# A two-layer graph network on Trainium2: ids, keys, a copy and span counts take other places in the order

**Profiler page.** The page is one execution under the profiler, slowest core; times in us unless marked ns, Lnnn a source line. Parts: engine busy times, 40 slices in busy tenths (PEclk is TensorE's granted clock), DMA queues, the critical chain, the costliest instruction groups (busy, mean ns, idle before and its releaser), DMA issues.

```text
span 5451.3 us, 120513 instructions
## 1 busy us (share of the span) xinstructions
PE 3900.8 (72%) x33107; PEld 3037.0 (56%) x33107; DVE 3303.6 (61%) x7367; ACT 2039.0 (37%) x4548; POOL 3655.4 (67%) x3908
## 2 busy tenths in 40 slices
PE   5666666666666656698778778877887775888882
PEld 4355555555555555466556556655665554666662
DVE  6999777777777777652222222222222226999996
ACT  4022222222222222353333333333333335888872
POOL 4677777777777777447777777777777774444441
PEclk8898888888888888899999999999999998999996
DMA  5233333333333332465555555555555558999998
GB/s 179 64 81 81 78 76 76 78 76 79 75 76 78 76 78 75 151 226 170 165 164 166 167 167 164 165 166 167 165 165 165 167 161 254 322 324 322 322 315 312
DMA packets 457999, 866.30 MB, mean 159 GB/s; under 512 B 122766, under 2 KB 276056, under 8 KB 457700
## 3 DMA queue, kind: packets, MB, share of 16 engines
q1 hardware_dynamic: 215031, 439.00, 26.2%
q0 software_dynamic: 177312, 379.95, 24.4%
q10 hardware_dynamic: 65620, 46.95, 2.6%
HBM read 558.92 MB, written 313.00 MB: 160 GB/s over the span
## 4 chain that ended last, share of the span: by engine, by line
POOL 45%; issue 20%; DMA 15%; DVE 7%; PE 6%; ACT 3%; POOLq 2%; SPq 1%; ACTq 0%; DVEq 0%
POOL parts L606 20%; POOL gat L588 13%; POOL rows L588 13%; DMA parts<-rows,sidx 7%; DMA rows<-parts 6%; DVE gat L1595 2%; ACT rows L1061 2%; PE ps L679 1%; PE ps L724 1%; DVE msg L1603 1%; PE ps L886 1%; PE ps L845 1%; PE ps L899 1%; POOLq L606 1%; PE ps L848 1%
## 5 line engine op out<-in xcount | busy, mean ns | idle before, releaser
L606 POOL DMA_INDIRECT parts<-rows,sidx x1664 | 1638.5, 985 | 519.1 <-issue 447.0
L768 PE MATMUL ps<-msg,to_node 128*128 128x128 f32 x3328 | 619.1, 363 | 737.1 <-DVE msg L1465 737.1
L845 PE MATMUL ps<-w_edge,gat 128*128 128x256 f32 x3328 | 1057.9, 401 | 1.0 <-ACT hot L1048 1.0
L768 PEld LDWEIGHTS ps<-msg,to_node 128*128 128x128 f32 x3328 | 572.6, 268 | 758.8 <-issue 758.8
L588 POOL DMA_INDIRECT gat<-table,sidx x832 | 793.9, 954 | 272.8 <-issue 269.1
L588 POOL DMA_INDIRECT rows<-table,sidx x832 | 791.6, 951 | 253.6 <-issue 250.2
L1061 ACT ACTIVATE rows<-ps 128x512 f32<-128x512 f32 x832 | 453.5, 600 | 1352.7 <-DMA parts<-rows,sidx 1266.0
L1553 DVE COPY rows<-srcf 128x8 f32 (+1 forms) x208 | 42.3, 204 | 1456.1 <-DMA parts<-rows,sidx 1456.1
L848 PE MATMUL ps<-hot,to_edge 128*128 128x256 bf16 x4992 | 855.7, 282 | 0.0
L1033 ACT ACTIVATE earlier<-ps,less_three 128x512 bf16<-128x512 f32 x416 | 263.0, 683 | 1202.6 <-PE ps L777 1140.4
L848 PEld LDWEIGHTS ps<-hot,to_edge 128*128 128x128 bf16 x4992 | 507.3, 102 | 291.8 <-issue 34.8
(11 more groups left out here) (235 smaller groups left out, 6927.2 us busy)
## 6 DMA issues: line engine op xcount, KB each, us to landing
rows<-parts SPq DMA_DIRECT2D x208, 1028.0 KB, 7.6
ea<-in_edge_attr SPq DMA_DIRECT2D x422, 256.0 KB
nodes_w<-table_b SPq DMA_DIRECT2D x208, 128.0 KB
parts<-rows,sidx POOLq DMA_INDIRECT x1664
nodes_w<-table_a SPq DMA_DIRECT2D x416, 64.0 KB, 5.2
gat<-table,sidx POOLq DMA_INDIRECT x832
rows<-table,sidx POOLq DMA_INDIRECT x832
x1w<-x ACTq DMA_DIRECT2D x208, 64.0 KB
```

Of the source, the lines that this page charges most:

```text
L606: nc.gpsimd.indirect_dma_start(out=parts, out_offset=bass.IndirectOffsetOnAxis(ap=sidx[:, s, j:j + 1], axis=0), in_=rows[:, s, j, :], in_o ...
L768: mmi = pe.matmul(out_ps, to_node[:, s % 2, j * P:(j + 1) * P], msg[:, s % 2, j * F:(j + 1) * F], start=(j == 0), stop=(j == J - 1))
L845: pe.matmul(z, eat[:, s % 2, j // 4, (j % 4) * P:(j % 4 + 1) * P], w_edge[:], start=True, stop=False)
```

**Starting point.**

| | us |
|---|---|
| median of three runs (5448.32 to 5451.26) | 5451.1 |
| the profiled execution | 5452.95 |
| its span in the trace | 5451.3 |
| DVE's first instruction of the histogram | 123.4 |
| POOL's 64 gathers ahead of the first edge loop | 128.7 to 213.7 |
| POOL's next gather, in the first edge loop | 233.35 |
| second table's first statistics | 2264.1 |

**Task.**

```python
h = relu(layernorm(x)); hw = h @ W.T                       # 4 heads of 32
att = leaky_relu(hw[src]·a_src + hw[dst]·a_dst)            # per edge and head
x = x + segment_sum(att * hw[src], dst)                    # first layer
h = relu(layernorm(x))
e = concat(h[src], h[dst], edge_attr)                      # first argument is row = src
m = relu(e @ W_weight + b_weight) * sigmoid(e @ W_gate + b_gate)
x = x + segment_sum(m, src)                                # second layer
```

**Patch.**

- `nodes(0)` on PE starts without the ids. The 32 transposes (`turn_ids`) stand behind the first four node tiles and ahead of `limits`; they wait until the fourth tile's outputs are taken out of PSUM. ACT's node loop has its first four steps unrolled for layer 0, and `ids_out` stands behind them.
- On DVE `group_windows` moves from ahead of the four last steps to behind the third of them. `keys` is split: the ids as integers and the first digit (`ids_of_gathers`, `key_of(0)`) behind the last step, the second digit (`key_of(1)`) behind the first eight indices.
- The digit masks (`hist_masks`) move from behind the histogram to between the last two splits of scores.
- The spans of the last loop, with PE's matmul, move from ahead of the first edge loop to behind it.
- SP issues the copies of x behind `nodes_done` and the second load of dst, no longer behind the last load of nodes.
- Before the first edge loop PE and ACT wait for one addition to `windows_known`. The wait for two stands where each engine reads the passes of the last loop.

```diff
-                if layer == 0:
-                    for k in range(LAST):
-                        sp.dma_start(last_rows(x1, k), last_rows(x, k)).then_inc(x_copied, 16)
...
                 else:
                     sp.sem_inc(ids_in, 16)
+            for k in range(LAST):
+                sp.dma_start(last_rows(x1, k), last_rows(x, k)).then_inc(x_copied, 16)
             passes = sp.value_load(passes_i[0:1, 0, 2:3], min_val=1, max_val=WINDOWS)
             with sp.Fori(0, passes) as w:
                 sp.wait_ge(pass_go[0], w + 1)
...
 
+            sp.wait_ge(windows_known, 2)
             passes2 = sp.value_load(passes_i[0:1, 1, 2:3], min_val=1, max_val=2 * WINDOWS)
...
             pool.sem_inc(all_placed, 1)
+            pool.wait_ge(windows_known, 2)
             passes2 = pool.value_load(passes_i[0:1, 1, 2:3], min_val=1, max_val=2 * WINDOWS)
...
 
-            for k, (g0, n) in enumerate(CH):
-                for s in range(2):
-                    pe.wait_ge(real_up, 2 * k + s + 1)
-                    for j in range(J):
-                        mmi = pe.transpose(ps[:, 4 * k + 2 * s + j // 4, (j % 4) * P:(j % 4) * P + n],
-                                           prep_real(k, s)[0:n, j * P:(j + 1) * P], ident[0:n, 0:n])
-                    mmi.then_inc(turned, 1)
-            pe.wait_ge(idx_up, 4 * len(CH))
-
             def node_turned(layer, t, s):
...
 
+            def turn_ids():
+                pe.wait_ge(node_out, XU + 1)
+                pe.wait_ge(node_ht, XU + 1)
+                for k, (g0, n) in enumerate(CH):
+                    for s in range(2):
+                        pe.wait_ge(real_up, 2 * k + s + 1)
+                        for j in range(J):
+                            mmi = pe.transpose(ps[:, 4 * k + 2 * s + j // 4, (j % 4) * P:(j % 4) * P + n],
+                                               prep_real(k, s)[0:n, j * P:(j + 1) * P], ident[0:n, 0:n])
+                        mmi.then_inc(turned, 1)
+                pe.wait_ge(idx_up, 4 * len(CH))
+
             def limits():
...
                     for s in range(XU):
                         node_turned(layer, s + 1, (s + 1) % XU)
                         node_products(layer, s, s)
+                    turn_ids()
                     limits()
                 with pe.Fori(0, T // XU - (1 - layer)) as i:
...
             pe.matmul(ps[:, 0, 0:1], before_3[:].rearrange("p r n -> p (r n)"), total[0:B, 1, B - 1:B], start=True,
                       stop=True).then_inc(first_ps, 1)
-            pe.wait_ge(counted_up, 1)
-            pe.matmul(ps[:, 2, 0:KH], ones[:], counted[:, 1, :], start=True, stop=True).then_inc(counted_ps, 1)
-            pe.wait_ge(windows_known, 2)
+            pe.wait_ge(windows_known, 1)
             passes = pe.value_load(passes_i[0:1, 0, 2:3], min_val=1, max_val=WINDOWS)
 
...
                 pe.wait_ge(copied0, q + 2)
                 find_places(U - 1, q - 1).then_inc(last_ps, 1)
 
+            pe.wait_ge(counted_up, 1)
+            pe.matmul(ps[:, 2, 0:KH], ones[:], counted[:, 1, :], start=True, stop=True).then_inc(counted_ps, 1)
             nodes(1)
             pe.wait_ge(a_second, 2 * T + 2)
...
                     root(layer * T + k, k)
                     if k > 0:
                         normalise(layer * T + k - 1, k - 1)
+                turned_out(layer, 0, 0)
                 if layer == 0:
+                    for s in range(XU):
+                        step(s, 0, s)
                     ids_out()
-                turned_out(layer, 0, 0)
-                with act.Fori(0, T // XU - 1) as i:
+                with act.Fori(0, T // XU - 2 + layer) as i:
                     for s in range(XU):
-                        step(XU * i + s, i, s)
+                        step(XU * (i + 1 - layer) + s, i + 1 - layer, s)
                 for s in range(XU):
                     step(T - 1 - XU + s, T // XU - 1, s, ahead=min(3, XU - s))
...
             nodes(0)
             act.wait_ge(x_copied, 16 * LAST)
             act.wait_ge(nodes_done, 1)
-            act.wait_ge(windows_known, 2)
+            act.wait_ge(windows_known, 1)
             passes = act.value_load(passes_i[0:1, 0, 2:3], min_val=1, max_val=WINDOWS)
 
...
                     link(nc.vector.tensor_copy(span[:, g0:g0 + n], ps[:, 5, k * P:k * P + n]))
                 passes_of(0, span[:, 0:G], 7)
 
-            def keys():
+            def ids_of_gathers():
                 dve.wait_ge(idx_up, 4 * len(CH))
                 link(nc.vector.tensor_copy(src_i[:, 0:G, :], srcf[:, 0:G, :]))
                 link(nc.vector.tensor_copy(src_i[:, G:G + V, :], srcf[:, 0:V, :]))
+
+            def key_of(d):
                 low = prep_low.rearrange("p (g j) -> p g j", j=J)
-                link(nc.vector.tensor_scalar(low, src_i[:, 0:G, :], 9, None, ALU.arith_shift_right))
-                link(nc.vector.tensor_copy(key[:, 0:G, 0, :], low))
-                link(nc.vector.tensor_scalar(low, src_i[:, 0:G, :], 4, B - 1, ALU.arith_shift_right, ALU.bitwise_and))
-                link(nc.vector.tensor_copy(key[:, 0:G, 1, :], low))
+                if d == 0:
+                    link(nc.vector.tensor_scalar(low, src_i[:, 0:G, :], 9, None, ALU.arith_shift_right))
+                else:
+                    link(nc.vector.tensor_scalar(low, src_i[:, 0:G, :], 4, B - 1, ALU.arith_shift_right,
+                                                 ALU.bitwise_and))
+                link(nc.vector.tensor_copy(key[:, 0:G, d, :], low))
+
+            def hist_masks():
+                link(nc.vector.tensor_copy(digit_i[:, 0:1], iota_p[:]))
+                link(nc.vector.tensor_scalar(digit_i[:, 1:2], digit_i[:, 0:1], J - 1, None, ALU.bitwise_and))
+                link(nc.vector.tensor_copy(digit[:, 2:3], digit_i[:, 1:2]))
+                link(nc.vector.tensor_scalar(digit_i[:, 1:2], digit_i[:, 0:1], 3, None, ALU.arith_shift_right))
+                link(nc.vector.tensor_copy(digit[:, 0:1], digit_i[:, 1:2]))
+                link(nc.vector.tensor_scalar(digit[:, 1:2], digit[:, 0:1], float(B // 2), None, ALU.add))
+                for h in range(2):
+                    link(nc.vector.tensor_scalar(same[:, h, :], iota_m[:].rearrange("p r n -> p (r n)"),
+                                                 digit[:, h:h + 1], None, ALU.is_equal))
+                link(nc.vector.tensor_scalar(iota_u, iota_u, digit[:, 2:3], None, ALU.is_equal))
 
             def take_stats(layer, t, i, s):
...
                 with dve.Fori(0, T // XU - 2) as i:
                     for s in range(XU):
                         step(i + 1, s)
-                if layer == 0:
-                    group_windows()
-                    keys()
                 for s in range(XU):
                     step(T // XU - 1, s, ahead=min(3, XU - s))
+                    if layer == 0 and s == XU - 2:
+                        group_windows()
                 if layer == 0:
+                    ids_of_gathers()
+                    key_of(0)
                     split_scores(T - 2, (T - 2) % XU)
+                    hist_masks()
                     split_scores(T - 1, (T - 1) % XU)
                 if layer == 1:
...
             nodes(0)
             for s in range(V):
                 next_gather(s, s)
+            key_of(1)
 
             def one_hot(s, g):
...
                 for s in range(U):
                     dve.wait_ge(hist_ps, U * i + s + 1)
                     one_hot_once(s, U * i + s).then_inc(hist_hot, 1)
-            link(nc.vector.tensor_copy(digit_i[:, 0:1], iota_p[:]))
-            link(nc.vector.tensor_scalar(digit_i[:, 1:2], digit_i[:, 0:1], J - 1, None, ALU.bitwise_and))
-            link(nc.vector.tensor_copy(digit[:, 2:3], digit_i[:, 1:2]))
-            link(nc.vector.tensor_scalar(digit_i[:, 1:2], digit_i[:, 0:1], 3, None, ALU.arith_shift_right))
-            link(nc.vector.tensor_copy(digit[:, 0:1], digit_i[:, 1:2]))
-            link(nc.vector.tensor_scalar(digit[:, 1:2], digit[:, 0:1], float(B // 2), None, ALU.add))
-            for h in range(2):
-                link(nc.vector.tensor_scalar(same[:, h, :], iota_m[:].rearrange("p r n -> p (r n)"), digit[:, h:h + 1],
-                                             None, ALU.is_equal))
-            link(nc.vector.tensor_scalar(iota_u, iota_u, digit[:, 2:3], None, ALU.is_equal))
             dve.wait_ge(hist_ps, G + U + 1)
             link(nc.vector.tensor_tensor(
...
 
-            part = B // 4
-            for r in range(4):
-                ins = nc.vector.tensor_copy(ends_of[r * B:(r + 1) * B, :],
-                                            total[r * B:(r + 1) * B, 3, r * part:(r + 1) * part])
-                ins.then_inc(prep_dve, 1)
-            step[0] += 4
...
-                                         ALU.add, ALU.min))
-            link(nc.vector.tensor_tensor(spans, spans, start_src[:, 0:2 * G], ALU.subtract))
-            passes_of(1, spans, 6)
```

(24 more changed lines are left out.)

12 lines of the change are left out of this document (1 added, 11 removed).

**Forecast.** POOL's gathers bound the first edge loop, so gains lie ahead of its restart: 7.32 + 8.49 + 1.48 + 11.85 = 29.1 us, 0 given back, from the 5451.1 us median to 5422.0 us, range 5416 to 5431.

**Outcome.** Change in run time: -0.57%.

The changed kernel takes 5423.35 us (median of 13 runs, 5416.26 to 5430.44), the kernel before 5452.11 us (median of 13): ratio 0.9943, 95% interval 0.9932 to 0.9954. The forecast was 5422.0 us, within 5416 to 5431. The profiled execution took 5423.21 us, its span is 5421.6 us.

The account below looks back on a forecast made before the run.

Parts of the forecast that it names:

- What bounds the kernel: First edge loop: POOL's gathers, 1.254 us each without a pause, set its length; moving the restart moves its end by as much.
- Part A: Kernel start: turning the ids behind the first four node tiles starts DVE's loop 7.32 us earlier, covered by 1.1 us.
- the forecast's bad case: Moved id transposes at half clock, up to twice 5.2 us: ACT ends near 46 us, the loop starts 2.3 us late.
- Part B: End of the first table, up to the histogram: moved keys, limits and copy of x save 8.49 us.
- Part C: Behind the histogram: without the digit masks there, DVE's next operation comes 1.48 us earlier.
- Part D: Spans of the last loop leave the place ahead of the first edge loop: 11.85 us gained, 0 given back behind it.
- Part E: SP's queue: the ten copies of x, now at about 121 us, are over before 176 us and cost 0.
- 1: Behind the first loop: the spans are not covered, costing 2 to 12 us, 5424 to 5434; chance 0.10.
- 2: Ahead of the histogram: the start gives 5 to 8 us less of 15.8, 5427 to 5430; chance 0.10.
- 3: POOL's gathers ahead: the copy slows their issue beyond 8.4 us of slack, POOL bounds the restart, 5427; chance 0.04.
- 4: Ahead of the first loop: ACT waits for a copy landing after 202.7 us, up to 5664; chance 0.03.
- 5: First loop: DVE starts earlier but the loop ends as before, gathers paced by something else, 5451; chance 0.02.

Follow-up runs that it names:

- masks_late: The changed kernel with the digit masks moved back behind the histogram; 5422.24 us (one run).

**Why the prediction was right.**

- **What bounds the kernel.** In every kernel the gathers ran on from the restart without a pause, at 948 to 956 ns each, and the end of the loop moved with the restart, within 3 us but for the two executions with slow gathers. Right.
- **Part A**, 7.32 us: 7.37 by the run that undoes it. The cover held by 43.29 - 42.00 = 1.3 us, forecast 1.1. The transposes took 3.07 us, not 5.2, at a granted clock of 0.97 (34 to 43 us). That clock doesn't explain the difference, as the rows give 1.00 for the first 24 of the kernel before too (16.3 to 20.4 us); a transpose of 128 rows took 0.40 us there and 0.28 here, and why stays open. So the 5.2 us had come from slow transposes, and twice that, the forecast's bad case, was more than any row bears out. That a gain beyond 7.3 was not counted was right: the eight matmuls of the limits took 2.04 us, 2.07 before.
- **Part B**, 8.49 us: 7.52 by its stage, 7.70 undone. The term is 0.8 to 1.0 us too large: in the changed kernel a wait of 0.74 us for a tile's load and one of 0.44 ahead of the histogram were not in it. The sum was right without being the whole account: it took keys and copy as one step, and the runs show that the first pays only with the second.
- **Part C**, 1.48 us: 1.22 by its stage, and with the masks' 2.28 us in part B no gain at all (masks_late).
- **Part D**, 11.85 us, none given back: 11.75 by its stage, 11.88 undone, with a margin of 0.26 us where 0.16 stood. The most exposed statement of the prediction, and it held.
- **Part E**, cost 0: right in the sum, wrong in a detail. The copy was issued at 124.37 us, not 121, because the load of one row behind the 103 rows held SP for 11.73 us. It was over at about 172 us, within the 176 given. POOL's 64 gathers took 85.3 us beside it, 84.9 before; the slack was 7.38 us, not 8.4, since they began 0.9 us later than forecast.
- **What came besides**: 0.35 and 0.34 us behind the histogram. Four matmuls took 0.63 us instead of 1.06, by the masks' move, as masks_late shows. PE had idled 1.56 us before them, where it had idled 3.06, and was granted the full 2.4 GHz instead of 1.2; the stretches of the changed kernel about the two small groups of matmuls (us, then busy us of PE, PEld, DVE, ACT, POOL, granted clock, DMA share, GB/s) show both levels, the second behind an idle 3.09 us:

```profile
180.40:182.20 1.80, 0.63 (x4) 0.52 (x4) 0.95 (x4) 0.00 (x0) 1.50 (x2) 1.00 0.32 75
184.70:186.70 2.00, 0.58 (x2) 0.50 (x2) 1.07 (x5) 0.00 (x0) 1.39 (x3) 0.50 0.14 34
```

- **Luck.** These gains and the 0.50 us at the start, 1.19 us that no term had, nearly made up for parts B, C and D, which fell 0.97, 0.26 and 0.10 us short. So the restart's 29.00 against 29.1 is closer than its terms. By undoing them the account closes: A, B and D cost 7.37 + 7.70 + 11.88 = 26.95 us, C and the 0.35 behind it bring 1.57, and the start 0.50: 29.0. Behind the restart 2.85 us more came, 1.6 of them in the last matmuls by chance, and 2.1 us went in the later stages.
- **The rivals.** 1: no, but a margin of 0.26 us can't be called safe; 5.3 us of extra work cost 5.06. 2: about 1 us of the 5 to 8. 3: 0.4 us at most, with 7.38 us of slack left. 4: its mechanism exists, from a copy issued near 180 us, through the score rows. 5: no.

**What to carry to other kernels.**

Find the one instruction from which a paced loop runs on without a pause, and price every edit by what it does to that instruction; work that moves behind the loop is free only up to the wait that it fills, and the value load at its end belongs to the work and not to the spare time. Where two moves touch the same wait, undo each alone as well as both: here one half was worth more than the whole, and the other cost time without it. Before filling an idle gap on VectorE, look at what GpSimd is doing in it.

**What the runs showed of the hardware.**

- VectorE's masks took 5 to 7 times as long beside GpSimd's casts: 2.46 us instead of 0.34 each (128x128), 1.88 instead of 0.35 (128x256); those of 128x1 took 0.15 us in both places.
- A load of 103 rows of 8 KB was issued in 0.25 us, but the two small loads behind it stood for 12.46 us on SP; with 96 and 7 rows all the loads were issued in 1.25 us, and the thin tail of the copy behind them, from about 148 to 172 us, was gone.
- An indirect gather's mean was 948 to 951 ns in twelve of the fourteen profiled executions and 955 to 956 in two, with the same text of the loop around it; over 1600 gathers that is 10 us, a third of the whole gain of this change.
- Four matmuls of 128x32 took 0.63 us at the higher granted clock behind an idle of 1.56 us (after), and 1.06 at the lower one behind 3.06 and 3.08 us (before, masks_late).
- Copies of 6.4 MB between two tables in memory, beside POOL's gathers, didn't slow the gathers' issue measurably (85.3 against 84.9 us for 64).
